# Coefficients made in the first attention pass and loaded eight chunks at a time, third product summed by TensorE

## The chip, the cores and the metric

The kernel runs on one core of a Trainium2 chip. The metric is device microseconds of one execution; smaller is better. A measured time is the median of several executions.

## The reference

A graph of 12500 nodes and 200000 edges (sorted by destination) goes through two attention layers and one equivariant message layer:

```
h = relu(layernorm(x));  x = x + conv2(conv1(h))        # two transformer convolutions, 4 heads of 32
h = relu(layernorm(x));  x = x + tensor_product_layer(h)
# tensor_product_layer, for every edge e = (src i, dst j), edge_attr has 9 numbers a[0:9]:
#   h[i] = 32 scalars s[u] and 32 vectors v[u, 0:3]
#   sums over edges into node j of:  a0*s[u];  a[1..3]*s[u];  a0*v[u,i];  sum_i a[1+i]*v[u,i];
#                                    sum_i v[u,i] * sum_j W3J[i,j,k]*a[4+j]   for k = 0..2
# then five 32x32 weights, applied to the sums, and 1/sqrt(10)
```

So every edge needs 13 coefficients: nine of the form `sum_j W3J[i,j,k] a[4+j]` (seven of these have one term, two have two), the three `a[1..3]`, and `a0`.

## The kernel before

Edges lie in *tiles* of 128 (one edge per partition), three tiles make a *chunk* (`C = 3`), 521 chunks in all (`NT`). Nodes lie in 98 *blocks* of 128. A *step* is one chunk against one block; a chunk whose edges end in two blocks is visited twice, so there are 521 + 98 - 1 = 618 steps. Eight steps (24 tiles) make a group (`NCH = 8`, `T = 24`), 78 groups (`G`). All loops are unrolled. The stages follow one another, each in a block of its own with a barrier behind it:

- `step_tables`: which chunk and block each step has, and per step the edges' destination (`dlr`), weight (`wr`) and the 13 coefficients. For each of five blocks of 128 steps POOL gathers three tables by indirect DMA (L263: `dst_t`, `ew_t`, `attr_t`), TensorE transposes 11 tiles for each of three chunk parts (L302 to L306), VectorE and ScalarE copy them out (L383, L384, L317, L319), ScalarE writes eleven coefficients (L325), VectorE the two with two terms (L393, L396), SyncE stores them to `slot_coef` in DRAM (L281). After the last block VectorE packs the records of the steps (L402 to L408).
- node phase 0, attention pass 1, node phase 1, attention pass 2, node phase 2. In an attention pass POOL gathers the k and v rows of a chunk's sources with three indirect DMAs (L823) into a ring of 16 chunks; SyncE (`relay`) waits for each chunk to land, raises `landed`, and raises `free` when a ring slot has been used; TensorE turns one-hots, fetches q rows and sums messages; VectorE does the products (L1123, L1140), the one-hots (L1108) and the softmax maxima in small pieces, ScalarE copies. TensorE reads a step's block from a record table (`rec[0, 0]`).
- `message_pass`, the stage that the change rewrites most. POOL gathers rows of `h_planar` (L823). Every group ScalarE loads the group's coefficients (L1382) and copies them into PSUM (`co_ps`, L1414). Per step ScalarE makes the one-hots (L1429, L1436) and `a0*h` (L1434). VectorE multiplies the vectors with twelve coefficients (L1491, 1152 elements per partition, one input in SBUF and the coefficients in PSUM), the scalars with three (L1493), adds the first two of three products (L1503), adds the sums of an earlier step to the table (L1470), adds the third product (L1507). TensorE then does three matmuls of 352 columns (L1451), each shown as two passes. The matmuls of a step wait for L1507 (`rd`) and for the table sum of two steps before (`ad`); VectorE's L1491 waits for `landed` and for the matmuls of two steps before.
- `final_phase`.

What sets the order: each engine runs its instructions in program order, the engines meet in semaphores, and POOL works through the gathers as far as the ring lets it.

Of the kernel before, what the change touches and what calls it, by code (L numbers as in the profile page):

```python
# [28 lines left out]
P = 128  # L29
# [5 lines left out]
C = 3  # L35
# [6 lines left out]
AHEAD = 3  # L42
REC = 3
# [30 lines left out]
def ring_groups(nt):  # L74

    return ceil_div(nt, RING)

# [54 lines left out]
def build(nc, x_p, src_p, dst_t, dlast, ew_t, attr_t, weights, out):  # L132
# [5 lines left out]
    assert NT + NBE <= MASK and n_rows == NBE * P and dst_t.shape[0] == NT + 1 and G >= 6 and NBE >= 4 and NT >= 6 * RING  # L138
# [4 lines left out]
    coef_d = scratch("slot_coef", (P, SP, NCOEF), F32)  # L143
    rec_d = scratch("step_records", (REC, NBLK, P), F32)
    kv_d = [scratch(f"kv{l}", (NBE * P, 2 * D), F32) for l in range(2)]
# [4 lines left out]
    with ExitStack() as top:  # L150
# [8 lines left out]
        rec = top.enter_context(nc.sbuf_tensor("rec", [1, REC, NBLK * P], I32))  # L159
# [22 lines left out]
def step_tables(nc, sem, env):  # L182
# [6 lines left out]
    W3 = wigner_112()  # L189
    terms = {(i, k): [(j, float(W3[i, j, k])) for j in range(5) if abs(W3[i, j, k]) > 1e-9]  # L190
             for i in range(3) for k in range(3)}
    N_TWO = sum(len(t) == 2 for t in terms.values())
    R = C * P
    with ExitStack() as c:
        def sb(name, shape, dt=F32):
# [26 lines left out]
        rows_a = sb("rows_a", [P, 2, 9 * R])  # L222
        rows_df = sb("rows_df", [P, R])
        rows_dl = sb("rows_dl", [P, R])
        o_at = sb("o_at", [P, 9, P, C])
        second = sb("second", [P, N_TWO, R])
        o_co = sb("o_co", [P, 2, P * C, NCOEF])
        ps = [c.enter_context(nc.psum_tensor(f"pt{i}", [P, 4, P], F32)) for i in range(3)]
        pa = [c.enter_context(nc.psum_tensor(f"pa{i}", [P, 4, P], F32)) for i in range(4)]
# [5 lines left out]
        atc = sem("pre_attr"); coz = sem("pre_coef"); tw = sem("pre_two")  # L235
        st = [sem(f"pre_store{q}") for q in range(2)]
# [4 lines left out]

        single = [(3 * kk + i, 4 + terms[i, kk][0][0], terms[i, kk][0][1]) for kk in range(3) for i in range(3)
                  if len(terms[i, kk]) == 1] + [(9 + i, 1 + i, 1.0) for i in range(3)] + [(12, 0, 1.0)]

        def at(a):
            return o_at[:, a, :, :].rearrange("p n r -> p (n r)")

        @block.gpsimd
        def _(pool):
# [8 lines left out]
            for k in range(NBLK):  # L258
# [3 lines left out]
                for buf, tab in ((rows_d, "dst_t"), (rows_w, "ew_t"), (rows_a, "attr_t")):  # L262
# [5 lines left out]
        def _(sp):  # L268
# [1452 lines left out]
```

## Time and profile before

| | |
|---|---|
| median of 3 runs | 6897.51 us (6891.99 to 6899.93) |
| the profiled execution's own time | 6911.34 us |
| its span | 6909.7 us, granted TensorE clock 0.925 in the mean |
| PE, PEld | 66%, 49% of the span busy |
| DVE | 85% |
| ACT | 51% |
| POOL | 69% |
| step tables | start to 100.0 us |
| attention passes | first gather 252.1, last 4540.3 us |
| message pass | first gather 4762.4, last table sum 6791.99 us |

A row of the timeline gives start, length, engine, line and operation, output and inputs, shape, and in brackets how long the engine had been idle and what ended that. A busy DVE or POOL is an engine in an instruction, whatever that instruction waits for inside; so a gather that takes longer than its neighbours may be a gather that waits.

### The profile page before, as it was taken

What the parts mean: (1) busy time and instruction counts of PE and PEld (TensorE: products, weight loads), DVE (VectorE), ACT (ScalarE), POOL (GpSimd) and SP (SyncE); (2) the same over time, 40 slices, a digit from 0 to 9 for tenths busy, and PEclk for the clock granted to TensorE, in tenths of its full rate; (3) what the DMA queues carried; (4) which work ended last, traced back from release to release, by engine and by line L of the source; (5) the groups of instructions that cost most, each with busy time, mean ns of one, the idle gap of its engine ahead of it and who ended that gap; (6) DMA issues with size and microseconds to landing.
All of it is one profiled execution on the core that took longest, in us unless ns stands there. A gap on an engine that the chain in (4) does not pass through costs nothing. (4 is left out here: it accounts for less than half of the span.)

```text
span 6909.7 us, 131642 instructions
## 1 busy us (share of the span) xinstructions
PE 4529.4 (66%) x26486; PEld 3376.8 (49%) x26486; DVE 5897.9 (85%) x15548; ACT 3507.9 (51%) x11229; POOL 4766.9 (69%) x4814
## 2 busy tenths in 40 slices
PE   4666667677777666666677777742556666666668
PEld 3555555556666545555556665631323333333336
DVE  4677888889999867788888999987888899999996
ACT  5333334444444223333344444446667777778885
POOL 2577777777777257777777777724777777777772
PEclk7788999999999978998999999976999999999999
DMA  5433333333333343333333333323222222222222
GB/s 203 142 101 101 103 103 103 102 104 102 104 104 103 91 133 102 102 103 102 102 102 102 103 104 103 104 88 119 57 59 58 59 58 59 59 59 59 59 59 86
DMA packets 311498, 650.57 MB, mean 94 GB/s; under 512 B 94408, under 2 KB 169687, under 8 KB 309450
## 3 DMA queue, kind: packets, MB, share of 16 engines
q0 software_dynamic: 217104, 581.09, 29.7%
q1 hardware_dynamic: 82394, 48.94, 2.4%
q10 hardware_dynamic: 11232, 12.47, 0.7%
q8 instruction: 218, 3.57, 0.2%
q14 instruction: 550, 4.51, 0.2%
HBM read 571.58 MB, written 70.59 MB: 93 GB/s over the span
## 5 line engine op out<-in xcount | busy, mean ns | idle before, releaser
L823 POOL DMA_INDIRECT e_kv<-kv,e_idx x3126 | 3111.1, 995 | 967.1 <-issue 915.9
L1451 PE MATMUL m_agg<-m_vals,m_oh 128*128 128x352 f32 x3708 | 1272.8, 481 | 923.5 <-DVE m_vals L1507 923.3
L823 POOL DMA_INDIRECT m_hv<-h_planar,m_idx x1563 | 1527.4, 977 | 484.0 <-issue 463.2
L985 PE MATMUL e_agg<-e_vals,e_ohf 128*128 128x136 f32 x7488 | 1259.6, 308 | 458.5 <-DVE e_vals L1140 413.8
L1451 PEld LDWEIGHTS m_agg<-m_vals,m_oh 128*128 128x128 f32 x3708 | 666.7, 193 | 1529.3 <-issue 1260.8
L985 PEld LDWEIGHTS e_agg<-e_vals,e_ohf 128*128 128x128 f32 x7488 | 1032.2, 203 | 640.6 <-ACT e_vals L1052 409.3
L1063 ACT ACTIVATE e_qw<-e_q_ps 128x12 f32<-128x12 f32 x1248 | 240.0, 192 | 2123.0 <-DVE e_prod L1123 2112.0
L975 PE MATMUL e_q_ps<-qtab,e_ohT 128*128 x7488 | 1168.8, 297 | 26.9 <-ACT e_ohT L1038 26.5
L1123 DVE TENSOR_TENSOR e_prod<-e_kv,e_q_ps 128x384 f32<-128x384 f32 x1248 | 681.3, 546 | 464.7 <-SPq L794 401.2
L975 PEld LDWEIGHTS e_q_ps<-qtab,e_ohT 128*128 128x128 f32 x7488 | 1051.1, 209 | 41.4 <-issue 40.0
L964 PE MATMUL e_ohT_ps<-ident_b,e_oh 128*128 128x128 bf16 x3744 | 451.6, 233 | 807.0 <-DVE e_oh L1108 804.4
L1491 DVE TENSOR_TENSOR m_prod<-m_hv,m_co_ps 128x1152 f32<-128x1152 f32 x618 | 833.9, 1349 | 141.6 <-issue 125.6
L1140 DVE TENSOR_TENSOR e_vals<-e_kv,e_p_ps 128x384 f32<-128x384 f32 x1248 | 687.9, 551 | 104.6 <-issue 79.4
L1429 ACT ACTIVATE m_apart<-iota_b,m_dl 128x128 f32<-128x128 bf16 x1854 | 608.3, 391 | 327.6 <-PE m_agg L1451 313.5
L1038 ACT ACTIVATE e_ohT<-e_ohT_ps 128x384 f32<-128x384 bf16 x1248 | 606.5, 486 | 258.2 <-PE e_ohT_ps L964 237.4
L964 PEld LDWEIGHTS e_ohT_ps<-ident_b,e_oh 128*128 128x128 bf16 x3744 | 229.0, 101 | 1019.1 <-DVE e_oh L1108 1009.7
L1434 ACT ACTIVATE m_vals<-m_hv,m_co 128x128 f32 x1854 | 603.4, 388 | 168.6 <-SPq L794 167.8
L1108 DVE TENSOR_TENSOR e_oh<-iota_b,dlr 128x384 bf16<-128x384 bf16 x1248 | 683.0, 547 | 0.1
L1129 DVE TENSOR_REDUCE e_alpha<-e_prod 128x12 f32<-128x384 f32 x1248 | 678.4, 544 | 0.1
L1046 ACT ACTIVATE e_ohf<-e_oh 128x384 f32<-128x384 bf16 x1248 | 638.2, 511 | 17.3 <-PE e_agg L985 16.8
L1160 DVE TENSOR_TENSOR otab<-e_agg,otab 128x136 f32 x1248 | 357.9, 287 | 20.1 <-PE e_agg L985 3.8
L1436 ACT ACTIVATE m_oh<-m_apart,m_one 128x384 f32<-128x384 f32 x618 | 370.8, 600 | 0.0
(180 smaller groups left out, 5486.1 us busy)
## 6 DMA issues: line engine op xcount, KB each, us to landing
e_kv<-kv,e_idx POOLq DMA_INDIRECT x3126
kv<-n_kvs POOLq DMA_DIRECT2D x28, 896.0 KB, 4.9
m_hv<-h_planar,m_idx POOLq DMA_INDIRECT x1563
n_xin<-x_p SPq DMA_DIRECT2D x28, 448.0 KB, 4.1
skip<-n_kvs POOLq DMA_DIRECT2D x28, 448.0 KB, 5.6
n_sin<-skip SPq DMA_DIRECT2D x28, 448.0 KB, 4.9
slot_coef<-o_co SPq DMA_DIRECT2D x5, 2496.0 KB, 7.8
m_co<-slot_coef ACTq DMA_DIRECT2D x78, 156.0 KB
```

Source lines behind the costliest of these rows:

```text
L823: pool.indirect_dma_start(out=ring[:, s, :], out_offset=None, in_=table, in_offset=bass.IndirectOffsetOnAxis(ap=idx[:, q * RING * C + s:q ...
L964: last = pe.transpose(ohT_ps[:, r * P:(r + 1) * P], oh[:, q * T + ch * C + r, :], ident_b[:, :])
L975: last = pe.matmul(q_ps[:, ch % 2, r * QW:r * QW + D + H], ohT[:, ch % 2, r, :], qtab[:, bass.ds(col, D + H)], start=True, stop=True)
L985: last = pe.matmul(agg[:, ch % 2, 0:OW], ohf[:, ch % 2, r, :], vals[:, ch % 2, r, :], start=(r == 0), stop=(r == C - 1))
L1046: act.activation(ohf[:, u % 2, :, :], oh[:, q * T + u * C:q * T + (u + 1) * C, :], ACT.Copy).then_inc(S["ohf"], 1)
L1108: dve.tensor_tensor(oh[:, s:s + C, :], iota_b[:, :].unsqueeze(1).to_broadcast((P, C, P)), dlr[:, tiles(m, q, ch, C)].unsqueeze(2).to_broad ...
L1123: dve.tensor_tensor(prod[:, :, :], kv[:, bass.ds(chunk[1], C), 0:D], q_ps[:, ch % 2, 0:C * QW].rearrange("p (r w) -> p r w", w=QW)[:, :, 0:D],
L1129: dve.tensor_reduce(alpha[:, q, :, ch * C:(ch + 1) * C].rearrange("p h r -> p r h"), prod[:, :, :].rearrange("p r (h c) -> p r h c", h=H), ...
L1140: dve.tensor_tensor(vals[:, ch % 2, :, 0:D].rearrange("p r (h c) -> p r h c", h=H), kv[:, bass.ds(slot, C), D:2 * D] .rearrange("p r (h c) ...
L1429: last = act.activation(apart[:, ch % 2, r, :], iota_b[:, :], ACT.Square, scale=-1.0, bias=dl[:, q, s:s + 1])
L1451: last = pe.matmul(agg[:, ch % 2, 0:MW], oh[:, ch % 2, r, :], vals[:, ch % 2, r, :], start=(r == 0), stop=(r == C - 1))
L1491: dve.tensor_tensor(prod[:, ch % 2, :, :, :, :], by_vector, by_coef, ALU.mult).then_inc(pr, 1)
```

## The change

Coefficients leave `step_tables` (its third gather, 9 of its 11 transposes per part, the copies, the eleven ScalarE and four VectorE operations per block, the stores). The edge attributes come in a new host layout (`attr_p`, 24 tiles to a group, 66 groups). In attention pass 1 ScalarE loads them, makes eleven coefficients (and the second terms of two) in pieces behind each step, VectorE finishes two, ScalarE stores them by chunk, no longer by step. In the message pass SyncE loads them eight chunks at a time into an SBUF ring beside the gathered rows, and the products read them there; the copy into PSUM is gone. The records lose a row: TensorE decodes its block from the word that VectorE uses, and the message records go through DRAM. `rd` is raised by the first add; the third product is no longer added by VectorE, but by three more matmuls of 128 columns.

```diff
+HALF = RING // 2
+def coef_groups(nt):
+    return ceil_div(nt * C, T)
 # step_tables
-                for buf, tab in ((rows_d, "dst_t"), (rows_w, "ew_t"), (rows_a, "attr_t")):
+                for buf, tab in ((rows_d, "dst_t"), (rows_w, "ew_t")):
...
-            for k in range(NBLK):
-                q = k % 2
-                cols = slice(k * R, (k + 1) * R)
-                sp.wait_ge(coz, NCOEF * (k + 1))
-                sp.dma_start(env["coef_d"][:, cols, :], o_co[:, q, :, :]).then_inc(st[q], 16)
...
+            sp.wait_ge(rp, 1)
+            sp.dma_start(env["mrec_d"], mrec[:, :]).then_inc(mst, 16)
+            sp.wait_ge(mst, 16)
 # relay
-            t = (2 * m + q) * RING + j + AHEAD
+            if fetch and j % HALF == 0:
+                sp.wait_ge(fetched[j // HALF], 16 * (2 * m + q + 1))
...
+            t = (2 * m + q) * RING + j + ahead
...
             sp.sem_inc(S["free"], 1)
+            if fetch and (t % HALF == HALF - 1 or t == NT - 1):
+                fetch(sp, t // HALF)
 # attention_pass, TensorE
-                b = nc.values_load(rec[0:1, 0, bass.ds(step(m, q, ch), 1)], ...)
-                col = b * QW
+                word = nc.values_load(rec[0:1, bass.ds(step(m, q, ch) + BACK, 1)], ...)
+                col = pe.compute_val((word >> 14).with_bounds(...) * QW)
 # attention_pass 1, ScalarE, at the end of each step
+            def attributes(g):
+                if g < GC:
+                    act.dma_start(attr[:, g % 2, :, :], env["attr_p"][:, g, :, :]).then_inc(S["attr"][g % 2], 16)
+            def coefficients(g, ch):
+                if ch == 0:
+                    act.wait_ge(S["attr"][g % 2], 16 * (g // 2 + 1))
+                    if g >= 2:
+                        act.wait_ge(S["cst"][g % 2], 16 * (g // 2))
+                    for d, (_, _, (a, w)) in enumerate(double):
+                        act.activation(second[:, d, :], attr[:, g % 2, a, :], ACT.Copy, scale=w).then_inc(S["c2"], 1)
+                for col, a, w in single[2 * ch:2 * ch + 2]:
+                    act.activation(coef[:, g % 2, :, col], attr[:, g % 2, a, :], ACT.Copy, scale=w).then_inc(S["c1"], 1)
+                if ch == NCH - 1:
+                    act.wait_ge(S["c1"], len(single) * (g + 1))
+                    act.wait_ge(S["cd"], len(double) * (g + 1))
+                    act.nop(nofuse=True)
+                    act.dma_start(env["coef_d"][:, g * T:(g + 1) * T, :], coef[:, g % 2, :, :]).then_inc(S["cst"][g % 2], 16)
+                    attributes(g + 2)
 # attention_pass 1, VectorE, in step 5 of a group
+            def two_terms(g):
+                dve.wait_ge(S["c2"], len(double) * (g + 1))
+                for d, (col, (a, w), _) in enumerate(double):
+                    dve.scalar_tensor_tensor(out=coef[:, g % 2, :, col], in0=attr[:, g % 2, a, :], scalar=w, in1=second[:, d, :],
+                                             op0=ALU.mult, op1=ALU.add).then_inc(S["cd"], 1)
 # message_pass
+            def fetch(sp, half):
+                q, n = half % 2, min(HALF, NT - half * HALF) * C
+                sp.dma_start(co[:, q * HALF * C:q * HALF * C + n, :],
+                             env["coef_d"][:, half * HALF * C:half * HALF * C + n, :]).then_inc(cl[q], 16)
-            relay(nc, sp, S, L, NT, idx, env["src_p"], lastr, freed)
+            sp.dma_start(mrec[:, :], env["mrec_d"]).then_inc(ld, 16)
+            relay(nc, sp, S, L, NT, idx, env["src_p"], lastr, freed, HALF + 2, fetch, cl)
...
-                act.activation(co_ps[:, q, 0:T * NCOEF], co[:, q, :, :].rearrange("p t k -> p (t k)"),
-                               ACT.Copy).then_inc(cs, 1)
...
+                        third = prod[:, ch % 2, r, :, 2, :]
+                        if r == C - 1:
+                            pe.matmul(agg[:, ch % 2, D + 96:MW], oh[:, ch % 2, r, :], third, start=False, stop=False)
                         last = pe.matmul(agg[:, ch % 2, 0:MW], oh[:, ch % 2, r, :], vals[:, ch % 2, r, :],
                                          start=(r == 0), stop=(r == C - 1))
+                        if r < C - 1:
+                            pe.matmul(agg[:, ch % 2, D + 96:MW], oh[:, ch % 2, r, :], third, start=False, stop=False)
...
-                    by_coef = cp[:, q, s0:s0 + C, 0:12].rearrange("p r (k i) -> p r k i", i=3).unsqueeze(4)\
+                    by_coef = co[:, here, 0:12].rearrange("p r (k i) -> p r k i", i=3).unsqueeze(4)\
                         .to_broadcast((P, C, 4, 3, MUL))
...
-                                      cp[:, q, s0:s0 + C, 9:12].unsqueeze(3).to_broadcast((P, C, 3, MUL)),
+                                      co[:, here, 9:12].unsqueeze(3).to_broadcast((P, C, 3, MUL)),
...
-                    dve.tensor_tensor(out, flat(0), flat(1), ALU.add).then_inc(p01, 1)
+                    dve.tensor_tensor(out, flat(0), flat(1), ALU.add).then_inc(rd, 1)
                     if before:
                         add_sums(*before, col)
-                    dve.wait_ge(p01, done(m, q, NCH, ch + 1))
-                    dve.tensor_tensor(out, out, flat(2), ALU.add).then_inc(rd, 1)
```

## Rows read from the trace of the kernel before

**Rows 1.** Costliest groups: busy us, mean ns | idle us before, and what ended it.

```profile
L823 POOL DMA_INDIRECT m_hv<-h_planar,m_idx x1563 | 1527.4, 977 | 484.0 <-issue 463.2
L1063 ACT ACTIVATE e_qw<-e_q_ps 128x12 f32<-128x12 f32 x1248 | 240.0, 192 | 2123.0 <-DVE e_prod L1123 2112.0
```

**Rows 2.** Busy us and instructions of PE, PEld, DVE, ACT, POOL per stretch, message pass.

```profile
4790.00:4990.00 200.00, 118.92 (x336) 61.60 (x335) 171.28 (x280) 138.35 (x405) 152.42 (x157) 0.96 0.23 58
...
6390.00:6590.00 200.00, 134.43 (x401) 70.86 (x402) 200.00 (x335) 161.93 (x487) 152.66 (x156) 1.00 0.23 59
```

**Rows 3.** Timeline, message pass, an addition and the gather that starts behind it.

```profile
4903.98 0.55 DVE L1507 TENSOR_TENSOR m_vals<-m_vals,m_prod 128x384 f32<-128x384 f32 x1
4904.03 1.31 POOL L823 DMA_INDIRECT m_hv<-h_planar,m_idx  x1 [0.30 <-issue]
```

**Rows 4.** Timeline, step tables.

```profile
22.24 0.36 DVE L376 CAST rows_df<-rows_d 128x384 f32<-128x384 int32 x1 [7.67 <-DMA rows_a<-attr_t,t_i]
...
25.95 0.38 DVE L383 CAST dlr<-pt 128x128 bf16<-128x128 f32 x1 [2.76 <-PE pt L306]
...
88.88 0.81 DVE L408 SCALAR_TENSOR_TENSOR rec<-mix,raw 1x640 int32<-1x640 f32 x1
100.00 11.21 POOL L529 MEMSET otab<- 128x13328 f32 x1 [40.95 <-POOLq L194]
```

**Rows 5.** Tile rows_w, the small gather of the step tables.

```profile
DMA to landing us min/median/max: 3.1/4.4/6.9
```

**Rows 6.** Timeline, message pass, DVE and POOL, a stretch where VectorE waits for chunks.

```profile
4909.61 1.35 DVE L1491 TENSOR_TENSOR m_prod<-m_hv,m_co_ps 128x1152 f32<-128x1152 f32 x1 [0.88 <-issue]
...
4910.65 0.94 POOL L823 DMA_INDIRECT m_hv<-h_planar,m_idx  x1 [0.30 <-issue]
4910.89 0.45 DVE L1493 TENSOR_TENSOR m_vals<-m_hv,m_co_ps 128x288 f32<-128x288 f32 x1
4911.25 0.55 DVE L1503 TENSOR_TENSOR m_vals<-m_prod 128x384 f32<-128x384 f32 x1
...
4911.72 0.52 DVE L1470 TENSOR_TENSOR mtab<-m_agg,mtab 128x352 f32 x1
...
4913.32 1.36 DVE L1491 TENSOR_TENSOR m_prod<-m_hv,m_co_ps 128x1152 f32<-128x1152 f32 x1 [0.62 <-issue]
...
4914.40 0.94 POOL L823 DMA_INDIRECT m_hv<-h_planar,m_idx  x1 [0.30 <-issue]
```

**Rows 7.** Timeline, attention pass 2, a gather between two short operations.

```profile
3174.91 0.23 DVE L1204 TENSOR_TENSOR e_qbx<-e_pw,e_pc 1x92 f32<-1x92 f32 x1
3174.97 1.01 POOL L823 DMA_INDIRECT e_kv<-kv,e_idx  x1 [0.30 <-issue]
...
3175.08 0.24 DVE L1205 TENSOR_TENSOR e_pwx<-e_pw,e_pc 1x96 f32<-1x96 f32 x1
```

**Rows 8.** Timeline, message pass, a product that starts late, and the gather behind it.

```profile
4867.85 1.35 DVE L1491 TENSOR_TENSOR m_prod<-m_hv,m_co_ps 128x1152 f32<-128x1152 f32 x1 [1.09 <-issue]
4868.46 0.95 POOL L823 DMA_INDIRECT m_hv<-h_planar,m_idx  x1 [0.31 <-SPq L803]
```

**Rows 9.** Timeline, last gather, last matmuls and last table sum of the message pass.

```profile
6764.97 1.08 POOL L823 DMA_INDIRECT m_hv<-h_planar,m_idx  x1 [0.30 <-issue]
...
6789.31 2.01 PE L1451 MATMUL m_agg<-m_vals,m_oh 128*128 128x352 f32 x6 [0.98 <-DVE m_vals L1507]
6791.46 0.53 DVE L1470 TENSOR_TENSOR mtab<-m_agg,mtab 128x352 f32 x1 [1.81 <-PE m_agg L1451]
```

**Rows 10.** Timeline, attention pass 2, six narrow matmul passes.

```profile
4561.29 0.93 PE L985 MATMUL e_agg<-e_vals,e_ohf 128*128 128x136 f32 x6 [0.62 <-DVE e_vals L1140]
```

**Rows 11.** Timeline, attention pass 1, three operations of VectorE and a gather.

```profile
2270.84 1.49 POOL L823 DMA_INDIRECT e_kv<-kv,e_idx  x1 [0.30 <-issue]
2270.89 0.15 DVE L1202 TENSOR_SCALAR e_pc<-e_ne 1x24 f32<-1x24 f32 x1
...
2270.97 0.54 DVE L1108 TENSOR_TENSOR e_oh<-iota_b,dlr 128x384 bf16<-128x384 bf16 x1
```

More of the change, by code:

```diff
@@ L234, in step_tables @@
         rf = sem("pre_rowsf"); tr = sem("pre_tr"); ev = sem("pre_ev")
-        atc = sem("pre_attr"); coz = sem("pre_coef"); tw = sem("pre_two")
-        st = [sem(f"pre_store{q}") for q in range(2)]
+        mst = sem("pre_store"); ew = sem("pre_w")
         block = c.enter_context(nc.Block())
@@ L312, in _ @@
                 k, r = n // C, n % C
+                here = slice(k * R, (k + 1) * R)
                 act.wait_ge(tr, n + 1)
[L314 to L325 removed]
+                act.activation(wr[:, here].rearrange("p (n r) -> p n r", r=C)[:, :, r], pw[r][:, 0, :], ACT.Copy).then_inc(ew, 1)
         @block.vector
@@ L771, in attention_sems @@
     s["slot"] = [sem(f"a_slot{j}") for j in range(RING)]
+    s["attr"] = [sem(f"a_attr{q}") for q in range(2)]
+    s["cst"] = [sem(f"a_cst{q}") for q in range(2)]
     s["landed"] = sem("a_landed")
@@ L884, in attention_pass @@
         one = sb("one", [1, 1])
+        GC = coef_groups(NT) if L == 0 else 0
+        if GC:
+            attr = sb("attr", [P, 2, 9, T])
+            coef = sb("coef", [P, 2, T, NCOEF])
+            second = sb("second", [P, 2, T])
+            W3 = wigner_112()
+            terms = {(i, k): [(j, float(W3[i, j, k])) for j in range(5) if abs(W3[i, j, k]) > 1e-9]
+                     for i in range(3) for k in range(3)}
+            single = [(3 * k + i, 4 + t[0][0], t[0][1]) for (i, k), t in terms.items() if len(t) == 1] \
+                + [(9 + i, 1 + i, 1.0) for i in range(3)] + [(12, 0, 1.0)]
+            double = [(3 * k + i, *((4 + j, w) for j, w in t)) for (i, k), t in terms.items() if len(t) == 2]
+            assert len(single) + len(double) == NCOEF and len(double) == 2
         ohT_ps = psum("ohT_ps", [P, 1024], BF16)
@@ L1094, in turn @@
                                        scale=SCALE).then_inc(S["pp"], 1)
+                    if g < GC:
+                        coefficients(g, ch)
+            attributes(0)
+            attributes(1)
             copy_ohT(0, 0, 0)
@@ L1098, in _ @@
             turns(act, turn)
+            for q in range(2 if GC else 0):
+                act.wait_ge(S["cst"][q], 16 * ((GC + 1 - q) // 2))
         @block.vector
@@ L1298, in turn @@
                     chain(ch, 5)
+                    if ch == LAG and g < GC:
+                        two_terms(g)
                 if g < G:
@@ L1420, in group @@
                         act.wait_ge(ag, done(*back(m, q, ch)[:2], NCH, back(m, q, ch)[2]))
-                    if ch == 2 and n and not (isinstance(m, int) and m == G // 2 - 1 and q == 1):
-                        om, oq = prev(m, q)
-                        act.wait_ge(a0, done(om, oq, NCH, NCH))
-                        act.nop(nofuse=True)
-                        coefficients(act, om + 1, oq)
                     for r in range(C):
@@ L1433, in group @@
                         s = ch * C + r
[L1434 removed]
+                        act.activation(vals[:, ch % 2, r, 0:D], hv[:, bass.ds(first + r, 1), :], ACT.Copy,
+                                       scale=co[:, bass.ds(first + r, 1), 12])
                     act.wait_ge(sq, done(m, q, NCH, ch + 1))
@@ L1690, in chunk_columns, with attr_groups @@
         return _np.ascontiguousarray(out.reshape((-1, P)).T)
+    def attr_groups(a):
+        a = _np.asarray(a)
+        groups = coef_groups(NT)
+        out = _np.zeros((groups * T * P, 9), a.dtype)
+        out[:n_edges] = a
+        return _np.ascontiguousarray(out.reshape(groups, T, P, 9).transpose(2, 0, 3, 1))
     x_p = _np.zeros((NBE * P, D), x.dtype)
```

118 lines of the change are left out of this document (35 added, 83 removed).

## The prediction

> **What bounds the kernel now.** I read the page first. The chain of waits is of no help here: it ends in the final phase and covers about 1% of the span. The share of busy time names VectorE (85%), yet the costliest group is POOL's gathers. The groups say why: the 1563 gathers of the message pass take 977 ns each, and of the 484 us in front of them 463 are the fixed 0.30 us of issue [rows 1]. POOL hardly waits for anybody; a gather every 1.28 us is what the stage can give. The table of stretches confirms it: POOL does 157 gathers in 200 us at the start of the message pass and 156 near its end, while VectorE goes from 171 to 200 us busy [rows 2]. At the end VectorE has no idle time left: 335 instructions, 67 steps of five, are 2.99 us a step; the last step ends 26 us behind the last gather. So for most of the stage VectorE's work is free, and POOL's time is what counts. The attention passes have the same picture.
>
> Then I asked what makes a gather long. An undisturbed one takes 0.94 or 0.95 us [rows 6]. The mean is 977 ns, so 0.03 x 1563 = 47 us of the message pass are stretched gathers. One of them [rows 3] starts 0.05 us behind an addition with both inputs in SBUF and takes 1.31 us, 0.36 more. It is let in 0.41 us after that addition began, an addition of 384 elements. The same with 92 elements [rows 7]: started 0.06 behind L1204, 0.06 too long, let in at 0.12. From the two, about 1 ns per element: an operation with two SBUF inputs keeps a starting gather out while it reads. The product L1491, with its coefficients in PSUM, does not: in [rows 6] gathers start 1.04 and 1.08 us into it and take 0.94.
>
> **The change part by part.** The sum is against the profiled execution, 6911.34 us (span 6909.7), which lies 13.8 us above the median; I take that off at the end.
>
> Step tables. They end at 100.0 [rows 4]. What remains: two gathers per block of steps instead of three, 6 transposes instead of 33, three copies on VectorE and three on ScalarE. The first block's rows landed at 22.2, behind the big attribute gather; without it the second gather, issued at about 13, lands 4.4 us later [rows 5], at 17.4. From there [rows 4] give cast and subtraction plus 11 transposes in 25.95 - 22.24 = 3.7 us; with 2.75 us for eleven, six take 1.5, so a block takes 0.96 + 1.5 + 0.4 = 2.9. Blocks 0 and 1: done at 20.3 and 23.2. Blocks 2, 3 and 4 are gathered once the block two before has been transposed, which costs two issues (2.5 us) and the landing: done at about 28.5, 31.5, 37. Three record operations of 0.8 and the store of the message records (some 2 us) end it at 40. **Minus 60 us**, between -53 (landings of 6.9) and -64 (3.1). ScalarE's 7.5 us per block and the stores were the path, and they go.
>
> Attention pass 1. ScalarE gets 13 copies of 24 columns and two DMA issues in each of 66 groups; the nearest row is 192 ns for 12 columns [rows 1], so 0.2 x 858 = 170 us. They stand at a step's end, in front of a wait for VectorE's product, and that wait is 2112 us over 1248 steps, 1.7 us each [rows 1]; a step gets 0.4 us, the first 0.8. If that cover were gone it would be the 170. VectorE gets 132 operations of some 0.2 us, 26 us, in a pass whose pace is POOL's; groups 66 to 77, where VectorE is fullest, get none. TensorE decodes its block with one shift more, in idle time. The 18 MB of new loads and stores go through ScalarE's queue, not POOL's. **Plus 2 us**, between 0 and +28.
>
> Message pass, VectorE and TensorE. L1507 goes (0.47 us per step); the step then runs 1.28 + 0.36 + 0.47 to the table sum [rows 6] and 0.45 on, about 2.55. TensorE gets six passes of 128 columns beside six of 352 that take 2.01 [rows 9]. Six passes of 136 columns take 0.93 [rows 10], so a step's matmuls take 2.8 to 2.94. Since a step's product waits for the matmuls of two before, and those for the table sum, two steps take 2.94 + 2.65 + 0.1 us: 2.85 a step instead of 3.00. The upper bound is a narrow pass as dear as a wide one (see the rivals). With 67 steps to 52 chunks this is 3.7 us a chunk, below POOL's 3.84. So VectorE keeps up to the end, and only the tail gains: from 26 us behind the last gather [rows 9] to 1.7 (landing, below) + 2.6 + 2.9 + 0.5 and one further step of 2.85, 10.5. **Minus 15 us**, between 0 and -18.
>
> Message pass, POOL. The products now read the coefficients from SBUF. L1491 has 1152 elements, so by [rows 3, 7] it keeps a starting gather out for 1.2 us; L1493 adds 0.3, L1503 stays. Where VectorE waits for chunks, its product starts a fixed time after the third gather: 4910.65 + 0.94 = 4911.59 to 4913.32 is 1.73 us. The third gather of the next chunk then starts 1.04 to 1.08 us into the product [rows 6], today without harm; now it waits 0.12 to 0.16, say 0.14. A product that starts late meets it at 0.61 [rows 8] and holds it 0.59; I count one in eight as such. Mean: 0.20 us, and every chunk pays, since POOL is the pace: 521 x 0.20 = 104. The 97 second steps bring a product at no fixed phase: between 0 and 0.58 (a hold of 1.2 against gathers every 1.25, half of it on average), I take 0.45: 44. The 47 us of stretched gathers are counted in these or go with L1507: -47. **Plus 101 us**; with 0.10 or 0.35 a chunk and 0 or 0.58 a second step, +5 to +192.
>
> SyncE's loads of 156 KB come three chunks (11 us) ahead of use; the queue behind them is the index loads and `landed`, of which the ring holds six chunks more. Nothing. Freeing slots ten ahead in place of three changes nothing while POOL never waits.
>
> Sum: -60 + 2 - 15 + 101 = **+28**: 6939 on the profiled execution's scale, **6925** on the median's, 0.4% slower. Each 0.05 us of phase is 26 us.
>
> The Trainium skill (SBUF - State Buffer, section "SBUF: two separate sides") says that VectorE and GpSimd share one pair of ports under an exclusive lock, which a VectorE operation with two SBUF inputs takes against a GpSimd operation that reads SBUF, and holds for the whole instruction. Of the length the trace says less: 0.41 us out of 0.55 [rows 3]. Held for all of its 1.35 us, L1491 would cost 0.15 more per chunk, 78 us: 7003.
>
> **The rivals.** (a) *The hold does not come, or the gather slips past it*: by another 0.2 us of delay the third gather starts after the product's reads. Then half of the 47 us goes and the tail gains: -60 + 2 - 23 - 15 = -96, 6802; with half the waits left, 6840. For it: the margin is small. Against: L1507, L1503, L1108, L1204 all hold, whatever their shape. (b) *POOL is not let in between L1491, L1493 and L1503*, 0.04 us apart, so a gather caught at 1.06 waits until 2.05: 0.99 x 521 + 97 x 1.0 - 47 = 566, 7390. For it: [rows 11], where a gather waited 0.54 us across three operations in a row. Against: [rows 7], where it got in during 0.05 us between two operations of this very kind (0.12 to 0.17); those of [rows 11] begin with two with one SBUF input. (c) *TensorE becomes the pace*: narrow passes at the wide 0.31 us make 3.8 us a step, 618 x 3.7 = 2287 against 2028 us of stage: +260 - 58, 7100. It decides from 3.2 us a step on. Against it: [rows 10].
>
> **How the numbers follow.** Forecast 0.66, (a) 0.18, (b) 0.12, (c) 0.04. Its own range is 6860 to 6990, since the phase is read from few rows. A measurement of this kernel can tell about 0.2%, 14 us. In the forecast's case the time is slower with 0.65, within 14 us with 0.2, faster with 0.15. So faster: 0.18 + 0.10 = 0.28, same 0.13, slower 0.43 + 0.16 = 0.59. The range 6810 to 7000 leaves out (b) and (c) and little of (a).
>
> **What would show it.** The node phase begins near 40 us. Message gathers: mean near 1.05 us, not 0.977, with long ones starting inside L1491 and ending by its 1.2 us; attention gathers unchanged. If their mean is 0.96, (a) holds; if 1.3, (b). TensorE's twelve passes of 2.8 to 2.94; `issue` and `landed` waits in front of L1491 to the end of the stage, where today there are none. The forecast fails if the coupled product starts at another phase than 1.73 us after the third gather.

## The result, and the profile after

The changed kernel takes 6986.36 us (median of 4 runs, 6982.84 to 6987.66) against 6897.76 us before on the same chip: ratio 1.0125, 95% interval 1.0113 to 1.0138. It is 1.25% slower. The forecast was 6925 (0.4% slower), with a range of 6810 to 7000.

The profiled execution has a span of 6985.9 us against 6909.7, so 76.2 us more. Cut at four marks of the timeline, these 76.2 us lie as follows ("before" is [rows 4, 9] and the first message gather at 4762.4; "forecast" sorts the terms of the prediction the same way).

| stretch | before | after | difference | forecast |
|---|---|---|---|---|
| step tables, up to the clearing of otab | 100.00 | 36.43 | -63.6 | -60 |
| from there to the first message gather | 4662.4 | 4665.3 | +2.9 | +2 |
| first message gather to last table sum | 2029.6 | 2165.7 | +136.1 | +86 |
| final phase | 117.7 | 118.5 | +0.8 | 0 |

Within the message pass two numbers make the 136: the gathers' own time, 1679.9 us against 1527.4 (+152.5, forecast +101), and the tail from the start of the last gather to the last table sum, 11.0 us against 27.0 (-16.0, forecast -15).

First the costliest groups of the changed kernel (busy us, mean ns, then idle us ahead of them and what ended it); the first line answers to the first of [rows 1].

```profile
L790 POOL DMA_INDIRECT m_hv<-h_planar,m_idx x1563 | 1679.9, 1075 | 484.1 <-issue 476.1
L1462 PE MATMUL m_agg<-m_vals,m_oh 128*128 128x352 f32 x3708 | 1423.8, 473 | 699.5 <-DVE mtab L1483 514.1
...
L1502 DVE TENSOR_TENSOR m_prod<-m_hv,m_co 128x1152 f32 x618 | 837.4, 1355 | 542.4 <-issue 330.3
```

GpSimd still waits for nobody: of 484 us, 476 are the fixed time of issue. Its gathers have become 98 ns longer on the mean, and all of the stage's loss is in that column. VectorE now has 542 us of idle time in front of the product. It was given room, and the room was worth the tail at most.

The stretches of [rows 2] again (busy us and instructions of PE, PEld, DVE, ACT, POOL; then clock, DMA share, GB/s):

```profile
4790.00:4990.00 200.00, 133.54 (x599) 86.11 (x598) 130.91 (x201) 122.01 (x356) 155.45 (x147) 1.00 0.22 55
6390.00:6590.00 200.00, 165.82 (x761) 109.74 (x762) 162.96 (x252) 151.18 (x449) 155.80 (x146) 1.00 0.21 54
```

There are 147 and 146 gathers in 200 us where there were 157 and 156, and VectorE is at 163 us where it was at 200. One resource is freed, another is slower from the first chunk to the last.

Now the timeline of VectorE and GpSimd in a stretch like that of [rows 6]; start, length, engine, line.

```profile
4862.57 0.94 POOL L790 DMA_INDIRECT m_hv<-h_planar,m_idx  x1 [0.30 <-issue]
4862.91 1.36 DVE L1502 TENSOR_TENSOR m_prod<-m_hv,m_co 128x1152 f32 x1 [1.45 <-issue]
...
4863.81 1.27 POOL L790 DMA_INDIRECT m_hv<-h_planar,m_idx  x1 [0.30 <-issue]
...
4865.39 0.94 POOL L790 DMA_INDIRECT m_hv<-h_planar,m_idx  x1 [0.30 <-issue]
...
4866.64 0.94 POOL L790 DMA_INDIRECT m_hv<-h_planar,m_idx  x1 [0.30 <-issue]
4866.98 1.36 DVE L1502 TENSOR_TENSOR m_prod<-m_hv,m_co 128x1152 f32 x1 [1.44 <-issue]
...
4867.89 1.27 POOL L790 DMA_INDIRECT m_hv<-h_planar,m_idx  x1 [0.30 <-issue]
```

The third gather of a chunk starts 0.90 us into the product and takes 1.27 us, not 0.94. It ends at 4865.08, and the product of its own chunk starts at 4866.98, 1.90 us later. So the pattern repeats itself: where VectorE waits for chunks, every product starts at a time that its stretched gather has set. This is so in some 320 of the 521 chunks. The first line is of use too: a gather that began before the product is not stretched, and neither is the product. Only a gather that *starts* during the product pays.

Behind a chunk's second step it is another chain, which this timeline shows: the product at 4925.72 waited for TensorE's sums of two steps before, not for a chunk, and meets a gather earlier.

```profile
4922.40 0.95 POOL L790 DMA_INDIRECT m_hv<-h_planar,m_idx  x1 [0.30 <-issue]
4922.47 1.35 DVE L1502 TENSOR_TENSOR m_prod<-m_hv,m_co 128x1152 f32 x1
...
4925.72 1.36 DVE L1502 TENSOR_TENSOR m_prod<-m_hv,m_co 128x1152 f32 x1 [0.64 <-PE m_agg L1462]
4926.19 1.72 POOL L790 DMA_INDIRECT m_hv<-h_planar,m_idx  x1 [0.31 <-issue]
```

Over the whole stage 615 of the 1563 gathers start within a product, and together they are 205 us too long; no other group of gathers is. Some 320 of them are the third gathers of the first pattern (110 us in all). 104 are gathers like the one at 4926.19: they start 0.45 to 0.55 us into a product and wait 0.77 us, 80 us in all. Of the rest, 183 start near the end of the hold and wait 0.04 us. For the 433 gathers that start 0.10 to 1.12 us into a product and are visibly stretched, start plus excess comes to 1.22 to 1.24 us in nine cases of ten: the product keeps a gather out until its 1.23rd us.

The end of the step tables, which answers to [rows 4], and the end of the message pass, which answers to [rows 9]:

```profile
16.36 0.46 DVE L350 CAST rows_df<-rows_d 128x384 f32<-128x384 int32 x1 [1.61 <-DMA rows_w<-ew_t,t_i]
...
30.73 0.36 DVE L350 CAST rows_df<-rows_d 128x384 f32<-128x384 int32 x1 [1.24 <-DMA rows_w<-ew_t,t_i]
...
36.43 11.20 POOL L487 MEMSET otab<- 128x13328 f32 x1 [7.74 <-POOLq L197]
...
6856.34 1.30 POOL L790 DMA_INDIRECT m_hv<-h_planar,m_idx  x1 [0.30 <-issue]
...
6866.87 0.52 DVE L1483 TENSOR_TENSOR mtab<-m_agg,mtab 128x352 f32 x1 [2.24 <-PE m_agg L1462]
```

### The profile page after: what moved, and what is told of

Read it like the earlier page. It is cut to its first block and busy times, and to the rows that moved or that the text cites. A ratio compares the mean times of both kernels' runs of the same rounds, so it can differ in the third digit from the quotient of the medians.

```text
span 6985.9 us, 142764 instructions
## 1 busy us (share of the span) xinstructions
PE 4884.3 (70%) x30059; PEld 3770.2 (54%) x30059; DVE 5628.8 (81%) x15026; ACT 3531.8 (51%) x11924; POOL 4909.4 (70%) x4809
## 5 line engine op out<-in xcount | busy, mean ns | idle before, releaser
L790 POOL DMA_INDIRECT m_hv<-h_planar,m_idx x1563 | 1679.9, 1075 | 484.1 <-issue 476.1
L1462 PE MATMUL m_agg<-m_vals,m_oh 128*128 128x352 f32 x3708 | 1423.8, 473 | 699.5 <-DVE mtab L1483 514.1
L1502 DVE TENSOR_TENSOR m_prod<-m_hv,m_co 128x1152 f32 x618 | 837.4, 1355 | 542.4 <-issue 330.3
L1462 PEld LDWEIGHTS m_agg<-m_vals,m_oh 128*128 128x128 f32 x3708 | 560.1, 191 | 1000.9 <-issue 872.7
L1115 DVE TENSOR_TENSOR e_oh<-iota_b,dlr 128x384 bf16<-128x384 bf16 x1248 | 682.0, 547 | 0.1
L1465 PEld LDWEIGHTS m_agg<-m_prod,m_oh 128*128 128x128 f32 x2472 | 470.5, 190 | 261.8 <-issue 1.0
L1465 PE MATMUL m_agg<-m_prod,m_oh 128*128 128x128 f32 x2472 | 475.8, 274 | 0.0
```

Of the source, the lines that this page charges most:

```text
L790: pool.indirect_dma_start(out=ring[:, s, :], out_offset=None, in_=table, in_offset=bass.IndirectOffsetOnAxis(ap=idx[:, q * RING * C + s:q ...
L1115: dve.tensor_tensor(oh[:, s:s + C, :], iota_b[:, :].unsqueeze(1).to_broadcast((P, C, P)), dlr[:, tiles(m, q, ch, C)].unsqueeze(2).to_broad ...
L1462: last = pe.matmul(agg[:, ch % 2, 0:MW], oh[:, ch % 2, r, :], vals[:, ch % 2, r, :], start=(r == 0), stop=(r == C - 1))
L1465: pe.matmul(agg[:, ch % 2, D + 96:MW], oh[:, ch % 2, r, :], third, start=False, stop=False)
L1502: dve.tensor_tensor(prod[:, ch % 2, :, :, :, :], by_vector, by_coef, ALU.mult).then_inc(pr, 1)
```

## The experiments

They are named a_ where the changed kernel was edited and b_ where the kernel before was. Each ratio is to the kernel before, run on the same chip: 6898.88 us for a_psum, b_sbuf, a_split and a_scalars_first, 6901.09 for a_psum2, a_third_dve, a_fixed_coef and a_best2, 6897.94 for a_best3 and b_third.

**Is it the coefficients' place that stretches the gathers?** The reads go back to PSUM in the changed kernel (a_psum), or to SBUF in the kernel before, with nothing else changed (b_sbuf).

```
# a_psum: two lines in ScalarE behind landed(), and VectorE reads cp
+ act.activation(co_ps[:, ch % 2, 0:C * 12]..., co[:, bass.ds(first, C), 0:12], ACT.Copy).then_inc(cs, 1)
+ dve.wait_ge(cs, done(m, q, NCH, ch + 1))
- by_coef = co[:, here, 0:12]...      + by_coef = cp[:, :, 0:12]...   (and so in the second product)
# b_sbuf
- by_coef = cp[:, q, s0:s0 + C, 0:12]...   + by_coef = co[:, q, s0:s0 + C, 0:12]...   (and so in the second)
```

> The changed kernel, but in every step of the message pass ScalarE copies the chunk's 36 coefficients into PSUM and both products read them there; a third product in PSUM is not made. Theory (the product with two SBUF inputs keeps starting gathers out): gathers of the message pass fall from 1075 ns to about 955 ns, none starts late inside the product, the stage from 2166 to about 1990 us, the kernel to about 6810 us. Rival (the three more matmuls and the wait for the table sum pace the stage): gathers may shorten but the stage stays at 2166 us within 30. Rival (SyncE's coefficient loads stretch gathers): gathers stay at 1075 ns.

> The kernel before, with one edit: the two products of the message pass read the coefficients from SBUF in place of PSUM (ScalarE still makes the PSUM copy, nobody reads it). Theory: the long gathers of the changed kernel appear here too, mean 1060 to 1080 ns, stage 2029 to about 2170 us, kernel about 7035 us. Rivals: if the loss comes from the added matmuls or from SyncE's loads, 977 ns and 6898 us as before. It also shows whether the time from a chunk's third gather to its product (1.82 us in the median before, 1.94 after) grows with the hold alone.

a_psum measured 6954.72 us (ratio 1.0082, 1.0065 to 1.0099), b_sbuf 7073.08 (1.025, 1.0232 to 1.0267). The groups of gathers and products, of a_psum:

```profile
L790 POOL DMA_INDIRECT m_hv<-h_planar,m_idx x1563 | 1506.5, 964 | 567.1 <-issue 444.7
L1508 DVE TENSOR_TENSOR m_prod<-m_hv,m_co_ps 128x1152 f32<-128x1152 f32 x618 | 836.7, 1354 | 503.4 <-ACT m_co_ps L1441 495.8
```

and of b_sbuf:

```profile
L823 POOL DMA_INDIRECT m_hv<-h_planar,m_idx x1563 | 1716.6, 1098 | 483.5 <-issue 468.6
```

The cause is confirmed from both sides: one operand moved to SBUF makes the kernel before 174 us slower and its gathers 189 us longer; moved back, the changed kernel's gathers lose 173 us. b_sbuf has neither the added matmuls nor SyncE's loads, so these two rivals fall. But a_psum missed its time by 145 us. GpSimd is idle for 567 us instead of 484, so it waits, and the product waits 496 us for ScalarE's copy. The timeline of a_psum shows the new chain:

```profile
6002.99 0.99 ACT L1438 ACTIVATE m_apart<-iota_b,m_dl 128x128 f32<-128x128 bf16 x3 [0.95 <-PE m_agg L1466]
...
6003.88 0.18 ACT L1441 ACTIVATE m_co_ps<-m_co 128x36 f32 x1
...
6004.22 1.35 DVE L1508 TENSOR_TENSOR m_prod<-m_hv,m_co_ps 128x1152 f32<-128x1152 f32 x1 [0.82 <-ACT m_co_ps L1441]
```

ScalarE waits for the sums of two steps before, then does its three squares, and only then the 0.18 us copy for which VectorE stands. So the squares came into VectorE's path, and a step takes 3.3 to 3.4 us. The expectation had priced the copy and not what is queued ahead of it.

**The same with the squares out of the way (a_psum2).**

```
  if n or ch >= 2:
-     act.wait_ge(ag, ...two steps before)
+     act.wait_ge(a0, ...two steps before)      # ScalarE's own
  ... three squares ...
+ if n or ch >= 2: act.wait_ge(ag, ...two steps before)
  landed(act, chunk)
+ act.activation(co_ps..., co..., ACT.Copy).then_inc(cs, 1)
```

> The changed kernel with the coefficients of each step copied into PSUM by ScalarE (0.18 us), as in a_psum, but with ScalarE's three squares (0.98 us) moved ahead of its wait for the message sums, so that the copy is the first thing behind that wait. Theory (SBUF reads of the product hold GpSimd; a_psum lost its gain only to the order of ScalarE): gathers 0.95 us at any phase, no long wait of VectorE on the copy, VectorE's step near 3.0 us, the stage paced by the gathers at 1.25 us each; time = before 6898 - 62 (step tables) - 16 (tail) = 6820, range 6805 to 6840. Rival: the copy itself is what costs (VectorE still waits for it about 500 us in all, steps of 3.3 us): 6940 to 6960.

It measured 6842.32 us (ratio 0.9916, 0.9899 to 0.9932), 22 us above the 6820 of the theory and 144 us below the changed kernel. The groups of a_psum2, by line, with up to three releasers each:

```profile
L790 POOL DMA_INDIRECT m_hv<-h_planar,m_idx x1563 | 1511.8, 967 | 484.1 <-issue 474.3 <-DMA m_idx<-src_p 8.1 <-SPq L765 1.8
L1510 DVE TENSOR_TENSOR m_prod<-m_hv,m_co_ps 128x1152 f32<-128x1152 f32 x618 | 836.6, 1354 | 397.3 <-ACT m_co_ps L1443 386.3 <-SPq L756 6.9 <-PE m_agg L1468 1.7
...
L1443 ACT ACTIVATE m_co_ps<-m_co 128x36 f32 x618 | 124.6, 202 | 387.8 <-PE m_agg L1468 161.1 <-issue 117.5 <-SPq L756 103.2
```

GpSimd is the pace again (484 us idle, all but 10 of it issue). The expectation of "no long wait on the copy" failed, though: the product waits 386 us for the copy, and the copy waits 388 us, for the landing of chunks (which costs nothing, since GpSimd is the pace) and 161 us for the message sums of two steps before. So sums, copy and product now stand in a row, and the 0.2 us of the copy lengthens each pair of steps: at the end of the stage a step takes 3.0 us (pairs of 6.0) where it takes 2.9 in the changed kernel. With 67 steps to 52 chunks that is 3.87 us a chunk, just above GpSimd's, and VectorE falls behind: the last product starts 31 us behind the last gather (4.9 us in the changed kernel), and the tail is 37.1 us where the theory had counted on the changed kernel's 11.0. That is 26 us too many. Against them stand 16 us which the theory's time left out although it named shorter gathers: they take 1511.8 us, not the 1527.4 of the kernel before. The other 12 us are no work of the kernel: the profiled execution of the kernel before lay 13.8 us above its median, that of a_psum2 1.7 us, and the theory's terms were differences of profiles. The gathers also miss the expected 950 ns a little (967): 282 of them now start behind the one addition of two SBUF inputs left, L1522, and are 36 us too long together.

**How does the hold depend on the product's length and place?** a_split makes three products of 384 elements out of one of 1152; a_scalars_first issues the small product (0.36 us until the next can start) ahead of the big one, so that the big one starts later after the landing.

```
# a_split
- dve.tensor_tensor(prod[:, ch % 2, :, :, :, :], by_vector, by_coef, ALU.mult).then_inc(pr, 1)
+ for r in range(C): ... dve.tensor_tensor(prod[:, ch % 2, r:r + 1, :, :, :], ...of record r...).then_inc(pr, 1)
# a_scalars_first: the statement that writes vals[:, ch % 2, :, D:D + 96] moved ahead of the one that writes prod
```

> The changed kernel with the big product as three operations of 384 elements, 0.47 us apart, coefficients still in SBUF. Theory (the port is free between two such operations, about 0.05 us, and a waiting gather gets it): the longest wait falls from 1.05 to 0.4 us, the third gather, 0.9 us into the product, meets the end of the second piece and waits 0.05 or less, or the third piece and waits 0.4; mean of the gathers 970 to 1020 ns, kernel 6830 to 6910 us. Rival (operations in a row hold the port without a break): still waits of up to 1.05 us and more, mean 1075 ns or more, kernel 6986 us or more.

> The changed kernel with the short product (288 elements) issued ahead of the big one, same work. Theory (the loss is a matter of the phase at which the next chunk's third gather meets the product): the big product starts 0.37 us later, the gather meets it 0.53 instead of 0.9 us in and waits 0.65 instead of 0.3; about 0.35 us more in some 400 chunks with one step, gathers 1075 to about 1160 ns, kernel 6986 to 7100 us or more. Rival (what counts is how much of the time the port is held, not when): no change, 6986 us.

a_split measured 6934.63 us (ratio 1.0055, 1.0039 to 1.0071), gathers 1031 ns; a_scalars_first 7117.41 (1.0317, 1.0296 to 1.0338), gathers 1160 ns. In the latter the product starts 2.28 us behind the third gather instead of 1.92, the next third gather 0.52 us into it instead of 0.88, and it waits so much the longer. The order of the operations, not the work, costs 131 us against the changed kernel; about 28 of the 133 us by which the gathers grow are at the small product, which now leads and keeps 186 starting gathers out, the rest at the big one. a_split gained 52 us and missed its expected 1020 ns by a little. Fifteen of its gathers are 1.96 to 2.38 us long, as in this timeline of a_split:

```profile
5223.13 1.49 DVE L1504 TENSOR_TENSOR m_prod<-m_hv,m_co 128x384 f32 x3
...
5223.90 2.37 POOL L790 DMA_INDIRECT m_hv<-h_planar,m_idx  x1 [0.30 <-issue]
5224.53 0.45 DVE L1506 TENSOR_TENSOR m_vals<-m_hv,m_co 128x288 f32 x1
5224.90 0.55 DVE L1516 TENSOR_TENSOR m_vals<-m_prod 128x384 f32<-128x384 f32 x1
5225.37 0.52 DVE L1483 TENSOR_TENSOR mtab<-m_agg,mtab 128x352 f32 x1
```

Here a gather was kept out from 0.77 us into the products until the addition L1516 had read, 1.43 us in all, across the borders of three operations. That is the forecast's rival (b), and it exists: in 15 gathers of this kernel, 20 us in all. The other 115 us of stretching were waits for one operation.

**Why does the product come 0.1 us later than in the kernel before?** The median from the end of the third gather to the product, where VectorE waits for the chunk, is 1.82 us before, 1.81 in b_sbuf and 1.92 in the changed kernel. In the latter the coefficients' address depends on the chunk's slot as well, so one more address comes from a register between the wait and the instruction. a_fixed_coef takes it away: a tile of constants (0.5) stands for the coefficients, in SBUF like them, so this kernel leaves the real coefficients out and its messages are not the reference's.

```
- by_coef = co[:, here, 0:12]...            + by_coef = fix[:, :, 0:12]...
- co[:, here, 9:12].unsqueeze(3)...         + fix[:, :, 9:12].unsqueeze(3)...
- scale=co[:, bass.ds(first + r, 1), 12]    + scale=fix[:, r, 12:13]
```

> The changed kernel, but VectorE's two products and ScalarE's copies take their coefficients from one fixed SBUF tile (all 0.5) at a fixed address, so the messages aren't the reference's. Hold of the read as before, one address fewer to be computed between the wait for a chunk and the instruction. Theory: the product comes 1.92 us after the chunk's third gather, against 1.81 in the kernel before and in b_sbuf, because of the second address taken from a register; then it is 1.81 here, the next third gather starts 0.11 us later in the product and waits 0.11 us less: 505 chunks times 0.11 at most, 320 at least: -35 to -56 us, 6930 to 6951, gathers 1.04 to 1.05 us. Rival: SyncE's longer relay of the landing makes the 1.92: then nothing changes, 1.92 and 6980 to 6990.

It measured 6948.05 us (ratio 1.0068, 1.0048 to 1.0089), 38 us less than the changed kernel. Its gathers:

```profile
L790 POOL DMA_INDIRECT m_hv<-h_planar,m_idx x1563 | 1643.9, 1052 | 484.1 <-issue 476.0
```

The median is 1.81 us again, and the next third gather starts 1.00 us into the product. The gathers are 36 us shorter in all, and 0.11 us times the 320 chunks in which VectorE waits for the landing is 35. The longer relay of SyncE is in this kernel too, so it isn't the cause. The median moves a little by other things as well: in b_third below, with the addresses of the kernel before, it is 1.76.

**What is TensorE's part worth?** a_third_dve puts the third product's addition back on VectorE in the changed kernel, b_third does TensorE's part alone in the kernel before.

```
# b_third (a_third_dve is the reverse, in the changed kernel); lines are left out at ...
+ pe.matmul(agg[:, ch % 2, D + 96:MW], oh[:, ch % 2, r, :], prod[:, ch % 2, r, :, 2, :], start=False, stop=False)
...
- dve.wait_ge(p01, done(m, q, NCH, ch + 1))
- dve.tensor_tensor(out, out, flat(2), ALU.add).then_inc(rd, 1)
```

> The changed kernel, but the third product is added by VectorE again (two adds of 384 elements, nine of TensorE's matmul passes, as before); coefficients still read from SBUF. It tells what the TensorE part of the change was worth. If TensorE's sum saved time only in the tail (15 us) and in the steps that come as second ones of a chunk, this one takes 15 to 60 us more than the changed kernel: 7000 to 7045, gathers 1.08 to 1.11 us. If the TensorE part cost time (its step had become the bound), it takes less than 6986.

> The kernel before with the TensorE part of the change alone (third product summed by three matmul passes more, VectorE's second add gone), coefficients in PSUM as before. The forecast gave this part -15 us, all in the stage's tail (26 us to 11 us). One of the two 384-element adds with two SBUF inputs goes too, and the gathers' mean of 0.977 against 0.947 undisturbed (47 us over 1563) comes from these two adds: half of it would be -23 us more. Theory: -15 to -40, 6858 to 6883, gathers 0.96 us. Rival: the longer TensorE step (12 passes) delays the sums and eats the gain: within 7 us of 6898.

a_third_dve measured 7058.89 us (ratio 1.0229, 1.0209 to 1.0249), 72 us above the changed kernel and more than the 60 that I had allowed; b_third measured 6853.33 (0.993, 0.9913 to 0.9946), 45 us below the kernel before. The gathers of a_third_dve:

```profile
L790 POOL DMA_INDIRECT m_hv<-h_planar,m_idx x1563 | 1751.7, 1121 | 484.1 <-issue 476.1
```

and of b_third:

```profile
L823 POOL DMA_INDIRECT m_hv<-h_planar,m_idx x1563 | 1490.2, 953 | 483.6 <-issue 463.6
```

So TensorE's part is no cost in either kernel. In b_third 37 us of the gathers' time go (1527.4 to 1490.2), against 23 expected, and the tail is 15.5 us instead of 27.0. With the coefficients in SBUF it is worth more still, 72 us, and all of them are gathers: the tail of a_third_dve is 11.0 us, as in the changed kernel. The addition itself holds none of them (no gather of a_third_dve starts inside L1509 or L1513), but it makes a step 3.0 us long where VectorE never waits, and at that pace product after product meets a gather 0.7 us in:

```profile
5204.28 1.35 DVE L1497 TENSOR_TENSOR m_prod<-m_hv,m_co 128x1152 f32 x1
5205.00 1.45 POOL L790 DMA_INDIRECT m_hv<-h_planar,m_idx  x1 [0.30 <-issue]
```

274 gathers of a_third_dve are caught 0.65 to 0.75 us into a product, 140 us in all; in the changed kernel only two are.

**Can both be had, and does the same thing cost the attention passes too?** There the one-hot's comparison (L1115; L1108 in the kernel before) reads two SBUF inputs. a_best2 is a_psum2 with a copy of the row of numbers in PSUM; a_best3 has VectorE make the copy of the coefficients in place of ScalarE.

```
# a_best2, on a_psum2
+ dve.tensor_copy(iota_ps, iota_b[:, :]).then_inc(S["init"], 1)       # once per pass, 128 free columns of e_p_ps
- dve.tensor_tensor(oh[:, s:s + C, :], iota_b[:, :].unsqueeze(1)...
+ dve.tensor_tensor(oh[:, s:s + C, :], iota_ps.unsqueeze(1)...
# a_best3: VectorE, behind landed(), in place of ScalarE's copy
+ dve.tensor_copy(cp, co[:, here, 0:12]).then_inc(cs, 1)
+ dve.wait_ge(cs, done(m, q, NCH, ch + 1))
```

> a_psum2, and in both attention passes the one-hot's comparison reads its row of numbers from PSUM instead of SBUF, so that its 384-element operation (L1108) no longer has two SBUF inputs. There the gathers are 0.99 us on the mean against 0.95 elsewhere. Theory (any two-input read from SBUF on VectorE holds GpSimd): attention gathers 0.95 us, 3126 times 0.04 = 125 to 140 us less than a_psum2: 6680 to 6700. Rival: attention is paced by something else as well, or the PSUM read makes the comparison slower (it is a fast bf16 operation): a gain under 60 us or a loss.

> As a_best2, but VectorE copies the 36 coefficients of a step into PSUM itself, right behind the landing of the chunk, and ScalarE is as in the changed kernel. In a_psum2 ScalarE stood idle only 3 us before its copies of the stage and the last product came 31 us after the last gather (10 us in the changed kernel): ScalarE had become full. Theory: with the copy on VectorE, whose shortest step in the changed kernel is 2.54 us, the tail falls back to 10 to 15 us: 15 to 20 us less than a_best2's 6723, 6700 to 6710. Rival: copy and the wait behind it (0.3 us a step or more) fill VectorE instead, the tail stays at 30 us or grows: 6720 to 6745.

a_best2 measured 6723.03 us (ratio 0.9741, 0.9725 to 0.9757), a_best3 6727.39 (0.9753, 0.9737 to 0.9769). The gathers and the comparison of a_best2:

```profile
L790 POOL DMA_INDIRECT e_kv<-kv,e_idx x3126 | 2963.7, 948 | 971.1 <-issue 889.5
L790 POOL DMA_INDIRECT m_hv<-h_planar,m_idx x1563 | 1513.8, 969 | 484.0 <-issue 475.5
...
L1116 DVE TENSOR_TENSOR e_oh<-e_p_ps,dlr 128x384 bf16<-128x384 f32 x1248 | 680.8, 546 | 0.1
```

In a_psum2 the attention gathers take 3104.7 us, 993 ns each; here 948. That is 141 us less for a comparison that is no faster and no slower. 119 of them arrive in the time. Both kernels beat both the kernel before and the changed one, a_best2 by 2.6% and 3.8%. In a_best3 the rival's side was right: the last product still starts 32 us behind the last gather (the 10 us that the expectation gives for the changed kernel run to the last table sum; the product's own number there is 4.9), and a step of VectorE takes 2.94 and 3.1 us by turns. The expectation's reason was wrong besides. It had read ScalarE as full from the 3.3 us of idle time ahead of its copies of the stage (L1447) alone; the 388 us stand one instruction earlier, ahead of L1443. It was the row of sums, copy and product, and moving the copy to VectorE keeps that row. The timeline of its end:

```profile
6596.73 0.20 DVE L1503 COPY m_co_ps<-m_co 128x36 f32 x1
6597.10 1.35 DVE L1509 TENSOR_TENSOR m_prod<-m_hv,m_co_ps 128x1152 f32<-128x1152 f32 x1 [0.17 <-DVE m_co_ps L1503]
...
6599.67 0.20 DVE L1503 COPY m_co_ps<-m_co 128x36 f32 x1
6600.04 1.35 DVE L1509 TENSOR_TENSOR m_prod<-m_hv,m_co_ps 128x1152 f32<-128x1152 f32 x1 [0.17 <-DVE m_co_ps L1503]
```

The copy costs 0.37 us of every step, 0.20 busy and 0.17 until its own result can be read.

## Why the prediction held, and which term was mis-sized

The time lies in the range, but the loss is three times the forecast one: 76 us on the profiles against 28. The sign by which the forecast was to fail, a product at another distance than 1.73 us from the third gather, came in: it is 1.92.

*What bounds the kernel.* Right: GpSimd's gathers, before and after. b_sbuf, a_scalars_first, a_fixed_coef and a_third_dve changed the gathers' sum by +189, +133, -36 and +72 us and the time by +174, +131, -38 and +73. a_psum is the exception (-173 and -32), since GpSimd waits in it.

*Step tables, -60.* Measured -63.6. The weights of the first block landed in time for a cast at 16.36, not 17.4, and the store of the message records took 2.1 us. Of the later blocks only the third and the fifth wait for a landing (casts at 23.66 and 30.73), where the forecast had three of them waiting, and VectorE's last record operation ends at 35.9 us.

*Attention pass 1, +2.* Measured +2.9 up to the first message gather, within what one profile can tell. ScalarE's 858 copies stayed behind its wait for VectorE.

*TensorE and the tail, -15.* The tail measured -16.0. A step's twelve passes take 2.69 us in the changed kernel, a little less than the 2.8 to 2.94 worked out from [rows 10], and the pairs of steps at the stage's end take 5.8 us, 2.90 a step against the forecast's 2.85. In the kernel before, this part alone gave -45 (b_third), 11.5 of it in the tail and the rest in the gathers, which the forecast had booked under the gathers. In the changed kernel, though, the tail does not show the step's merit: it is 10.8 us in b_sbuf and 11.0 in a_third_dve as well, where VectorE still does the second addition. Gathers that long let VectorE catch up by themselves. So the number of this term was right partly by luck.

*The stretched gathers, +101: the mechanism was right, the size was too small.* Measured +152.5, and this is nearly the whole miss (48 us on the profiles). The forecast let the product start 1.73 us behind the third gather, so that the next third gather would start 1.04 to 1.08 us into it and wait 0.14 us. It starts 0.88 us into it (median of 319 chunks) and waits 0.35. The difference of 0.21 has three parts:

- 0.11 us is the second address taken from a register, which a_fixed_coef removed. The forecast had looked at what the change adds between the wait and the instruction on no engine.
- 0.07 or 0.08 us lies in the 1.73 itself. It was read from one pair of rows [rows 6]; the median over the kernel before is 1.82. The range that I gave for a chunk was 0.10 to 0.35, and the truth lay at its end.
- 0.03 us is the length of the hold: 1.23 us, where two rows [rows 3, 7] had given 1.2.

Times 320 chunks that is 67 us. The forecast had set aside 0.20 a chunk and not 0.14, for late products like that of [rows 8], which for these chunks takes 19 us off. That leaves 48 us, nearly the whole miss.

The second steps came out near the forecast, but not by its reason. It gave each 0.45 us, and 0.20 to every chunk. Measured, the product of a second step costs next to nothing (0.04 us); the one behind it waits for TensorE's sums and keeps a gather out for 0.77 us, about once for each of the 97 second steps. That is 87 us with the small waits, against 97 x (0.45 + 2 x 0.20) = 82 in the forecast for the same chunks. The forecast's "no fixed phase" was wrong here, and the average was lucky.

The product's neighbours needed no term: no gather of the changed kernel starts in L1504 or L1514. That is their place, not their nature, for in a_split all 148 gathers that start in the small product are stretched.

The Trainium skill (SBUF - State Buffer, section "SBUF: two separate sides") has the lock held for the whole instruction. The forecast's sentence on it gave 7003, nearer to the 6986 than the forecast was, but for another reason, since it was the place of the product that had been missed; the hold measured here is 1.23 of the product's 1.36 us. The difference of 0.13 us is the same for the 384-element operations (0.42 of 0.55). One might think that a gather does its first 0.13 us without the port, so that a hold of 1.36 us looks like one of 1.23. The timeline speaks against it: 182 gathers of the changed kernel start 0.05 to 0.10 us ahead of a product, as at 4922.40 above, would then want the port within the product, and none of them is stretched. What the 0.13 us are stays open. The same section of the Trainium skill says that whichever starts first keeps the other out; here a product that starts during a gather takes 1.36 us like any other (4862.91 in the timeline above), so on VectorE's side no waiting shows.

*The rivals.* (a) needed the next third gather to start 1.2 us or more into the product; the edit moved it the other way, to 0.88. (b) did not happen in the changed kernel, whose longest gather is 1.99 us (a wait of 1.05, less than one hold); it happened 15 times in a_split, where five operations with two SBUF inputs follow each other. (c) did not happen.

So the changed kernel's 88.6 us can be written as step tables -62 (rounded; from the profiles -63.6), TensorE's part -45 (b_third), and +157 for the SBUF operand plus +38 for its address (a_fixed_coef): 6898 - 62 - 45 + 157 + 38 = 6986. The sum closes by construction, since the 157 is a_fixed_coef's 6948 less the first three terms. It also depends on the order: TensorE's part is worth 72 us and not 45 once the operand is in SBUF (a_third_dve), which leaves 184 for the operand. An independent measurement is b_sbuf, which has the operand without the address but with VectorE's second addition: 174.

## What to carry to other kernels

Where GpSimd's instructions set the pace, ask of every VectorE operation whether both of its inputs lie in SBUF, and put one of them into PSUM if it is small or constant: here a 0.2 us copy of one such operand into PSUM gave 144 us back (a_psum2), and another one, in the attention passes, gave another 119 (a_best2). An engine that is given idle time gains nothing if the edit lengthens the one that is never idle. Where a loss depends on when two instructions meet, take their distance as a median over hundreds of cases, not from a pair of rows, and count the addresses that the edit adds behind the wait.

## What the runs showed of the hardware that was not expected

- A further operand address taken from a register delays an instruction that stands right behind a wait by 0.11 us (1.81 us to 1.92, gone again in a_fixed_coef).
- A starting gather is kept out by the product until 1.23 us from its beginning, with hardly any scatter (1.22 to 1.24 for nine in ten of 433). An operation of 384 elements keeps it out until 0.42 of its 0.55 us. A gather that starts 0.05 to 0.10 us ahead of the product is not kept out.
- Between operations with two SBUF inputs that follow each other, GpSimd is mostly let in, but not always: 15 gathers of a_split took 1.96 to 2.38 us, across up to three operations. What decides it is open.
- A comparison of 384 bf16 elements takes the same time (546 and 547 ns) whether its second operand is bf16 in SBUF or f32 in PSUM.
